# A fused attention and expert layer: the fourth row set turned inside the first key product, the second key part ahead of the first scores, and the first queries' rope on three engines

**Profiler page.** The page is one execution under the profiler, slowest core; times in us unless marked ns, Lnnn a source line. Parts: engine busy times, 40 slices in busy tenths (PEclk is TensorE's granted clock), DMA queues, the critical chain, the costliest instruction groups (busy, mean ns, idle before and its releaser), DMA issues.

```text
span 149.7 us, 3214 instructions; the slowest of 8 cores (148.3 to 149.7 us)
## 1 busy us (share of the span) xinstructions
PE 138.0 (92%) x1147; PEld 111.6 (75%) x1147; DVE 108.4 (72%) x332; ACT 90.4 (60%) x239; POOL 71.6 (48%) x82
## 2 busy tenths in 40 slices
PE   6988999988999989999997999999999999999960
PEld 4757888855798748876675679999988888787840
DVE  1786789985566686989899679628958254868783
ACT  3077578999675785688969372046685416473321
POOL 0274899999486553900354185410583032360221
PEclk9999999999999999999999999999999999999995
DMA  4899980550000000099600000230005200000034
GB/s 133 187 274 306 336 233 2 200 227 0 4 0 0 0 7 0 2 269 296 278 9 0 0 4 0 70 88 4 2 4 149 61 4 0 0 0 0 0 138 142
DMA packets 5487, 12.84 MB, mean 86 GB/s; under 512 B 1096, under 2 KB 2376, under 8 KB 5088
## 3 DMA queue, kind: packets, MB, share of 16 engines
q1 hardware_dynamic: 5328, 12.32, 26.6%
q0 software_dynamic: 144, 0.33, 0.8%
HBM read 11.58 MB, written 1.06 MB: 84 GB/s over the span
## 4 chain that ended last, share of the span: by engine, by line
PE 73%; DVE 9%; POOL 8%; DMA 3%; ACT 3%; issue 2%; SPq 1%; DVEq 0%; POOLq 0%
PE s_bank L652 12%; PE t_bank L680 11%; PE t_bank L652 6%; PE y_bank L544 5%; PE y_bank L680 4%; PE s_bank L506 4%; PE t_bank L515 4%; DMA x_meta_sb<-early 3%; POOL xn L1040 3%; PE t_bank L453 3%; PE t_bank L519 3%; PE t_bank L459 3%; PE t_bank L456 3%; PE y_bank L554 2%; PE y_bank L563 2%
## 5 line engine op out<-in xcount | busy, mean ns | idle before, releaser
L810 ACT ACTIVATE probs<-s_bank,neg_max 128x208 f32<-128x208 f32 x64 | 27.5, 448 | 8.9 <-DVE neg_max L1238 6.8
L1238 DVE CUSTOM_DVE_ANT_0 s_bank<-s_bank,mask_sb 128x208 f32<-128x208 f32 x64 | 22.4, 403 | 10.3 <-PE s_bank L506 10.1
L1119 POOL TENSOR_TENSOR wu_lo<-wu_raw,wu_hi 128x512 fp32r<-128x512 f32 x8 | 10.7, 1350 | 23.8 <-ACT wu_hi L756 15.3
L810 ACT ACTIVATION_READ_ACCUMULATOR probs<-s_bank,neg_max 128x1 f32 x64 | 14.0, 219 | 0.0
L652 PE MATMUL s_bank<-x2T_hi,wd_hi 128*128 128x256 f32 (+1 forms) x36 | 11.9, 330 | 0.0
L652 PE MATMUL s_bank<-x2T_lo,wd_hi 128*128 128x256 f32 (+1 forms) x36 | 11.5, 319 | 0.0
L652 PE MATMUL s_bank<-x2T_hi,wd_lo 128*128 128x256 f32 (+1 forms) x36 | 11.4, 318 | 0.0
L1229 DVE COPY pT_rest<-t_bank 80x512 f32<-80x512 f32 x16 | 10.8, 675 | 0.7 <-PE t_bank L519 0.7
L515 PEld LDWEIGHTS t_bank<-ident_sb,probs 128*128 128x128 f32 x64 | 6.7, 141 | 5.6 <-issue 5.6
L680 PE MATMUL t_bank<-wu_hi,h_hi 128*128 128x512 f32 x27 | 10.6, 394 | 0.2 <-DVE h_lo L1450 0.2
L1450 DVE TENSOR_TENSOR h_lo<-h_sb,h_hi 128x512 fp32r<-128x512 f32 x8 | 6.0, 756 | 6.7 <-ACT h_hi L756 6.6
(11 more groups left out here) (220 smaller groups left out, 403.6 us busy)
## 6 DMA issues: line engine op xcount, KB each, us to landing
wu_raw<-wu SPq DMA_DIRECT2D x1, 2304.0 KB, 14.6
w_raw<-early SPq DMA_DIRECT2D x6, 256.0 KB, 7.2
wd_raw<-wd SPq DMA_DIRECT2D x1, 1536.0 KB, 7.6
wo_raw_sb<-early SPq DMA_DIRECT2D x1, 1024.0 KB, 11.5
x_all<-early SPq DMA_DIRECT2D x3, 256.0 KB, 3.4
wd_raw<-wd SPq DMA_DIRECT2D x1, 768.0 KB, 6.3
comb_wide<-comb_rows_dram SPq DMA_DIRECT2D x3, 256.0 KB, 4.2
out_rows<-x_all SPq DMA_DIRECT2D x3, 256.0 KB, 2.0
```

Source lines behind the costliest of these rows:

```text
L810: nc.scalar.activation(probs[:, c % 2, g, :], s_bank[g][:, 0:WINDOW], ACT.Exp, bias=neg_max[:, c % 2, g:g + 1], scale=-1.0, accum_out=row_ ...
L1119: nc.gpsimd.tensor_tensor(wu_lo[:, e % BUFS, :], wu_raw[:, e, :], wu_hi[:, e % BUFS, :].bitcast(F32), ALU.subtract).then_inc(wu_lo_ready, 1)
L1238: nc.vector.tensor_tensor_reduce(out=s_bank[g][:, 0:WINDOW], in0=s_bank[g][:, 0:WINDOW], in1=mask_sb[:, c // REP, :], scale=-SCALE, scalar ...
```

**Starting point.**

| what | value |
|---|---|
| time, median of 3 | 151.26 us (150.85 to 152.03) |
| profiled execution, its own time | 151.5 us |
| its span, slowest core (core 0) | 149.7 us (cores: 148.3 to 149.7) |
| mean granted TensorE clock, by core | 0.990 to 1.000 |
| PE busy | 138.0 us, 92% of the span |
| DVE busy | 108.4 us, 72% |
| ACT busy | 90.4 us, 60% |
| POOL busy | 71.6 us, 48% |
| chain that ended last | PE 73%, DVE 9%, POOL 8%, DMA 3%, ACT 3% |

**Reference program.**

```python
x = x + layernorm(attention(layernorm(x)))   # x: 2 x 2048 x 512, float32
x = x + layernorm(experts(layernorm(x)))
# attention: 16 heads of 32, 4 key/value heads, window 128 and 16 meta keys
q, k = apply_rope(q, pos), apply_rope(k, pos)   # x * cos + rotate_half(x) * sin
scores = where(allowed, q @ k.T * scale, -inf)
y = softmax(scores) @ v @ Wo + bo
# experts: softmax router, top 2 of 8, weights renormalised
h = gelu(x @ wd[e].T + bd[e]) * combine[e]
out = sum_e(h @ wu[e].T + combine[e] * bu[e]) + shared_expert(x)
```

**Patch.** The transposes of set 3 go between the second and the third part of `keys(0)`'s product, where they stood behind it. Of the six products on `warm` among the first transposes three are left out. `keys(1)` moves from behind the first scores to ahead of them. The rope of the first queries (`q_first`) was four steps of VectorE in the PSUM bank; now ScalarE moves both tiles' rows out with the bias, GpSimd multiplies by the cosine, and VectorE swaps, multiplies by the sine and adds. ScalarE's copy of the second tile's rows in chunk 1 is left out for that. VectorE ropes the first keys in one go behind `xT_low(3)`, where `xT_low(3)` stood in the midst of it; variance and shift of set 3 are computed earlier, and `rsqrt_in(3)` stands ahead of the first `w_low` on GpSimd. The loads have another order.

```diff
--- before.py
+++ after.py
@@ -109,7 +109,7 @@
 
 def turns():
 
-    uses = [(("xT", 0), "t0"), (("xT", 1), "t1"), (("xT", 2), "t2"), (("k", 0), "s0"), (("xT", 3), "s2"),
+    uses = [(("xT", 0), "t0"), (("xT", 1), "t1"), (("xT", 2), "t2"), (("xT", 3), "s2"), (("k", 0), "s0"),
             (("q_first", 0), "y"), (("q", 1), "t0")]
     late = {0: [("k", 1), ("q", 2)],
             1: [("q", 3)],
...
@@ -309,7 +309,7 @@
             before = [u for u in ORDER[:at] if BANK_OF[u] == BANK_OF[use]]
             if use == ("vr", 0):
                 pe.wait_ge(q_first, 1)
-                pe.wait_ge(q_second_moved, 1)
+                pe.wait_ge(q_lead_moved, 1)
             elif before:
                 wait_emptied(pe, before[-1])
             if BANK_OF[use] == "y" and use[0] == "out":
...
@@ -366,14 +366,14 @@
             load("x_meta", x_meta[:, :], ld_meta)
             load("w_k", w_raw[:, K_PART, :, :], ld_w[K_PART])
             load("x1", x_all[:, 2, :], ld_x1)
+            load("w_q0", w_raw[:, Q_PART, :, :], ld_w[Q_PART])
             load("b_col", b_col[:, :, :], ld_bcol)
             load("cs0_0", cs[0][:, :, K_COLS[0]], ld_cs0[0])
-            load("w_q0", w_raw[:, Q_PART, :, :], ld_w[Q_PART])
             load("w_q1", w_raw[:, Q_PART + 1, :, :], ld_w[Q_PART + 1])
+            load("w_q2", w_raw[:, Q_PART + 2, :, :], ld_w[Q_PART + 2])
             load("mask_0", mask_sb[:, 0, :], ld_mask[0])
+            load("w_q3", w_raw[:, Q_PART + 3, :, :], ld_w[Q_PART + 3])
             load("cs0_1", cs[0][:, :, K_COLS[1]], ld_cs0[1])
-            load("w_q2", w_raw[:, Q_PART + 2, :, :], ld_w[Q_PART + 2])
-            load("w_q3", w_raw[:, Q_PART + 3, :, :], ld_w[Q_PART + 3])
             load("w_v", w_raw[:, V_PART, :, :], ld_w[V_PART])
             load("xb", x_all[:, 3:5, :], ld_xb)
             load("mask_1", mask_sb[:, 1:TILES, :], ld_mask[1])
...
@@ -428,7 +428,9 @@
                 return psum_of(use)
 
             def x_transposes(n):
-                bank = take("xT", n)
+                turn_rows(n, take("xT", n))
+
+            def turn_rows(n, bank):
                 pe.wait_ge(xn_ready[n], 1)
                 rows = rows_of(n)
                 for c in range(KC):
...
@@ -443,7 +445,7 @@
 
                 return lambda xT, c: tile_pairs(xT, Q_AT[group])[:, c, :, 0:P]
 
-            def projection(use, m, moving, n, newest):
+            def projection(use, m, moving, n, newest, next_rows=None):
 
                 bank = take(*use)
                 rows = bank[:, 0:n] if use[0] not in ("q", "q_first") else bank[:, 0:n].rearrange("p (i n) -> p i n", i=2)
...
@@ -454,6 +456,8 @@
                 pe.wait_ge(w_lo_ready[m], 1)
                 for c in range(KC):
                     nc.tensor.matmul(rows, w_lo[:, m, c, :], moving(xT_hi, c), start=False, stop=False)
+                if next_rows is not None:
+                    turn_rows(3, next_rows)
                 wait_emptied(pe, ("xT", newest))
                 for c in range(KC):
                     last = nc.tensor.matmul(rows, w_hi[:, m, c, :], moving(xT_lo, c), start=False, stop=(c == KC - 1))
...
@@ -463,7 +467,8 @@
                 cols = K_COLS[part]
                 if part == 2:
                     pe.wait_ge(meta_copied, 2)
-                projection(("k", part), K_PART, columns(cols), cols.stop - cols.start, K_SETS[part])
+                next_rows = None if part else take("xT", 3)
+                projection(("k", part), K_PART, columns(cols), cols.stop - cols.start, K_SETS[part], next_rows)
 
             def value_rows(group):
                 cols = GROUPS[group]
...
@@ -578,13 +583,15 @@
             pe.wait_ge(warm_set, 1)
             keep_busy(16)
             pe.wait_ge(ld_eye, 16)
-            for n in range(3):
-                x_transposes(n)
-                keep_busy(2)
+            x_transposes(0)
+            x_transposes(1)
+            keep_busy(2)
+            x_transposes(META_SET)
+            keep_busy(1)
             keys(0)
-            x_transposes(3)
             queries(0)
             queries(1)
+            keys(1)
 
             for c in SLOTS:
                 scores(c)
...
@@ -597,8 +604,6 @@
                     queries(5)
                 if c in OUT_LOW:
                     out_low(OUT_LOW.index(c))
-                if c == 0:
-                    keys(1)
                 if c < 2:
                     queries(c + 2)
                 if c == 2:
...
@@ -789,10 +794,10 @@
                     act.wait_ge(q_roped, n - 2)
                 nc.scalar.activation(q_rows[:, n % 2, :], psum_of(use)[:, 0:QCOLS], ACT.Identity, bias=b_col[:, 0, m:m + 1]).then_inc(emptied["q"], 1)
 
-            def empty_second_queries():
+            def empty_lead_queries():
                 use = ("q_first", 0)
                 wait_full(act, use)
-                nc.scalar.activation(q_second_rows[:, :], psum_of(use)[:, P:2 * P], ACT.Identity, bias=b_col[:, 0, Q_PART:Q_PART + 1]).then_inc(q_second_moved, 1)
+                nc.scalar.activation(q_lead_rows[:, :], psum_of(use)[:, 0:QCOLS], ACT.Identity, bias=b_col[:, 0, Q_PART:Q_PART + 1]).then_inc(q_lead_moved, 1)
 
             def empty_values(half):
                 blocks = slice(half * BLOCKS // 2, (half + 1) * BLOCKS // 2)
...
@@ -868,10 +873,11 @@
             w_high(Q_PART)
             xT_high(3)
             w_high(Q_PART + 1)
+            act.wait_ge(ld_bcol, 16)
+            empty_lead_queries()
             w_high(Q_PART + 2)
+            empty_queries(1)
             w_high(Q_PART + 3)
-            act.wait_ge(ld_bcol, 16)
-            empty_queries(1)
             w_high(V_PART)
 
             for c in SLOTS:
...
@@ -908,8 +914,6 @@
                     empty_p(c - 1)
                 if c in (2, 4):
                     wo_high(c // 4)
-                if c == 1:
-                    empty_second_queries()
                 if c == 13:
                     y_high(2)
                 for e in DOWN_SLOTS.get(c, []):
...
@@ -1029,10 +1033,17 @@
                     pool.wait_ge(loaded, 16)
                 rope(q_place(n), rows, swap, table[:, 0], table[:, 1], q_swapped, n, q_roped)
 
+            def scale_first_queries():
+                cols = slice(BLOCK_AT[0], BLOCK_AT[0] + P)
+                pool.wait_ge(q_lead_moved, 1)
+                for n in range(2):
+                    if cols.stop > K_COLS[n].start and cols.start < K_COLS[n].stop:
+                        pool.wait_ge(ld_cs0[n], 16)
+                nc.gpsimd.tensor_tensor(qT[:, 0, 0, 0:P], q_lead_rows[:, 0:P], cs[0][:, 0, cols], ALU.mult).then_inc(q_first_scaled, 1)
+
             def rope_second_queries():
                 cols = slice(BLOCK_AT[2], BLOCK_AT[2] + P)
-                pool.wait_ge(q_second_moved, 1)
-                rope(qT[:, 0, 0, P:2 * P], q_second_rows[:, :], q_second_swap[:, :], cs[0][:, 0, cols], cs[0][:, 1, cols], q_second_swapped, 1, q_second_roped)
+                rope(qT[:, 0, 0, P:2 * P], q_lead_rows[:, P:2 * P], q_lead_swap[:, P:2 * P], cs[0][:, 0, cols], cs[0][:, 1, cols], q_second_swapped, 1, q_second_roped)
 
             def normalise_in(n):
                 pool.wait_ge(rs_in, n + 1)
...
@@ -1059,10 +1070,11 @@
             rsqrt_in(0)
             rsqrt_in(1)
             rsqrt_in(2)
+            rsqrt_in(3)
             w_low(K_PART)
-            rsqrt_in(3)
             w_low(Q_PART)
             w_low(Q_PART + 1)
+            scale_first_queries()
             w_low(Q_PART + 2)
             rope_queries(1)
 
...
@@ -1178,10 +1190,6 @@
                 nc.vector.tensor_tensor(xT_place(xT_lo, n), xT_in_bank(n), xT_place(xT_hi, n).bitcast(F32), ALU.subtract).then_inc(emptied["xT"], 1)
 
             def rope_in_bank(use, m, out, cols, roped):
-                rope_begun(use, m, out, cols)
-                rope_ended(use, m, out, cols, roped)
-
-            def rope_begun(use, m, out, cols):
 
                 wait_full(dve, use)
                 x, table = psum_of(use)[:, 0:out.shape[1]], cs[0][:, :, cols]
...
@@ -1192,9 +1200,6 @@
                 steps.mark(nc.vector.scalar_tensor_tensor(out, x, b_col[:, 0, m:m + 1], table[:, 0, :], ALU.add, ALU.mult))
                 steps.wait()
                 steps.mark(nc.vector.stream_shuffle(x, x, SWAP))
-
-            def rope_ended(use, m, out, cols, roped):
-                x, table = psum_of(use)[:, 0:out.shape[1]], cs[0][:, :, cols]
                 steps.wait()
                 steps.mark(nc.vector.scalar_tensor_tensor(x, x, b_col[:, 1, m:m + 1], table[:, 1, :], ALU.add, ALU.mult))
                 steps.wait()
...
@@ -1202,11 +1207,18 @@
 
             def rope_first_queries():
                 cols = slice(BLOCK_AT[0], BLOCK_AT[0] + P)
-                rope_in_bank(("q_first", 0), Q_PART, qT[:, 0, 0, 0:P], cols, q_first)
+                swap = q_lead_swap[:, 0:P]
+                dve.wait_ge(q_lead_moved, 1)
+                steps.mark(nc.vector.stream_shuffle(swap, q_lead_rows[:, 0:P], SWAP))
+                steps.wait()
```

(26 more changed lines are left out.)

**Estimate beforehand.** Up to 34 us a relay was taken to bound the kernel: TensorE, then VectorE's and GpSimd's queues. 1.2 us won in front less 0.2 to 0.3 lost gave 0.9 to 1.0: 150.3 us, range 149.2 to 151.4 (8 in 10).

**After the run.** Change in run time: +0.61%.

| | before | after |
|---|---|---|
| time, median of 13 runs | 151.52 us (150.85 to 152.06) | 152.50 us (151.42 to 153.12) |
| ratio of after to before | | 1.0061, 95% interval 1.0042 to 1.0080 |
| span of the slowest core in the profile | 149.7 us | 150.9 us |
| mean span over all cores and runs | 148.96 us | 149.61 us |
| cores with a mean granted clock below 0.987 | 0 of 248 | 19 of 104 |

The change made the kernel slower by 0.6%: 0.9 us by the ratio, 1.0 us between the medians. The means in the last two rows run over all cores of the compared executions; before is that of the runs beside the first four experiments. In 11 of the 13 executions after, the slowest core is one of the 19.

A forecast was written before the change was run, and what follows sets the result against it.

The forecast's parts named there:

- a front 1.2 us earlier: Before the first query product: fewer fill products and earlier fourth transposes start that product 1.2 us sooner.
- The key product starts 0.5 us earlier, the first query product at 12.9 instead of 14.08.: TensorE's front: three fewer fill products give about 0.5 us; the fourth transposes' split, a 0.69 us wait, runs beneath low products.
- The first scores stay at about 17.2.: On TensorE: the second key part, about 1.4 us, comes ahead of the first scores and offsets the earlier query product.
- The second scores: On TensorE's side: about 1.3 us earlier, since the second key part leaves the queue behind the first scores.
- The 1.4 us of the second key part: On TensorE, now ahead of the first scores: three rounds like the 0.60 us transposes, about 1.4 us.
- GpSimd's row keeps its length; 0.2 to 0.3 us are lost in the queues.: From the swap at 21.73 to 34.19 us GpSimd's row stays as long; VectorE's and GpSimd's queues lose 0.2 to 0.3.
- what would be won: Behind the last normalisation, ending at 34.19 us, the chain is almost all TensorE, so time won ahead is kept.
- The named way to the other side: Late cosine table and biases, or a granted clock fall: first scores 1 us later, 152.2 us; slower by over 1%: 0.08.

The follow-up runs named there:

- the first four experiments: Changed kernel with old statistics order (1.0014), six fill products (1.0068), or first queries' rope back on VectorE (1.0047); kernel before with new statistics order alone (1.0017).

**Why the prediction was wrong.**

Forecast were 150.3 us, 0.6% faster, by a front 1.2 us earlier of which the helper engines would leave 0.9 to 1.0. Measured were 152.50 against 151.52 us, 0.6% slower (1.0042 to 1.0080). Two things went wrong: the win of the front wasn't there, and the new order of the statistics cost what the forecast hadn't counted.

**The main cause of the loss, which the forecast did not see.** The variance of the fourth row set (set 3) stands ahead of the meta rows' normalisation in VectorE's queue, and its rows hadn't landed: VectorE waits 0.8 to 1.6 us on every core, and the meta transposes and the first key product wait with it. On GpSimd the inverse root of that variance, too, stands ahead of the low split of the key weight. So the second third of the key product waits for the same rows by a second way, and this is the one that ends last: on all eight cores it starts 0.05 or 0.06 us after that split ends (12.22 after 12.16 on core 5, where the kernel before had the split done at 10.32). With this order on both engines put back the kernel took 151.65 us, ratio 1.0014 (0.9989 to 1.0039), which gives back 0.7 of the 0.9 us (the changed kernel has 1.0042 to 1.0080); this order alone in the kernel before cost 0.44 us in the mean span of the cores (149.40 against 148.96). In the kernel before the same variance started at 8.2 to 9.3 us without a wait on a transfer, behind the meta rows' normalisation. How the cost divides between the two engines wasn't measured by a run.

**"The key product starts 0.5 us earlier, the first query product at 12.9 instead of 14.08."** This is the step that failed. On the core that the forecast read, the query product started at 14.01, and over the six cores with full clock at 14.01 in the mean, against 13.66 over all cores before. Even with the statistics in the old order it came only 0.2 us earlier (4.66 us after the start of set 3's variance instead of 4.89), though the key product did start 0.4 us earlier. The forecast took the idle stretches of TensorE as what could be won. But the query product needs the high split of set 3's rows, the split needs their transposes, and these need the normalised rows. On core 5 of the kernel before the normalised rows were done at 12.19, the transposes started at 12.55 and the query product at 13.83: by moving the transposes forward at most 0.36 us could be won there, as long as the normalised rows come no earlier. The way from the transposes to the query product keeps its length on that core, 1.28 us before and 1.29 after (12.83 to 14.12), so putting products beneath the split fills a gap and doesn't shorten the way. With the old order of the statistics, the transposes in the midst of the key product waited 0.4 to 0.9 us for the rows on all cores but one whose clock fell, and the product that started at 9.82 ended at 12.77, where the same core in the kernel before ran it from 10.40 to 12.06.

The order of the loads may have worked against it too: the rows of set 3 landed 4.6 to 5.8 us after their issue before and 5.2 to 6.0 after, where the next transfer issued is a 256 KB weight instead of 6 KB of biases. Over all profiles it was 5.4 us in the mean with the old order (4.4 to 5.9) and 5.7 with the new (4.8 to 7.9); the order alone wasn't tried.

**"The first scores stay at about 17.2."** They came at 18.5 on the core of the forecast, and 1.2 to 3.0 us later than before over the cores. The second scores were to come 1.3 us earlier on TensorE's side; they came at 20.82 instead of 20.80 on that core, and up to 1.8 us later on the others. The 1.4 us of the second key part were right, the win that was to pay for it wasn't there. And it would not have been enough: the first queries' rope, now on three engines, ended as late as the key part, since VectorE's add of two SBUF operands took 1.25 us behind GpSimd's weight split, where the multiply of the same size just ahead of it took 0.29. With the key part put back behind the scores, the scores started no earlier (4.52 us after the query product in both) and the time rose to 154.87 us. With that and the rope and the statistics all put back, 4.0 us remained, VectorE's line of low split, key rope and query rope, against 3.2 before, where the key rope had begun ahead of the low split. So the parts hide one another's costs. The rope put back alone shows 0.1 us on the way to the last input transposes, the key part put back alone 2.4 us of loss, and yet the two together win 0.27 us in the mean span: with both in the excess over the kernel before was 0.17 us, with both out 0.44, each with the statistics in the old order.

**"GpSimd's row keeps its length; 0.2 to 0.3 us are lost in the queues."** The first half held: from GpSimd's first query rope to the end of its last normalisation core 5 took 16.3 us before and 16.4 after. Only the sizes were off: GpSimd's rope began 0.76 us later on that core instead of earlier, and from the query product to the last input transposes 0.5 us were lost, not 0.2 to 0.3. Everything behind those transposes kept its length (114.7 to 115.6 us over the cores before, 114.8 to 115.3 after), so what was lost ahead of them was lost in full, as the forecast had said of what would be won.

**The named way to the other side** was a late table of biases and cosines, or a fall of the granted clock, at a price of 1 us. It had the late piece wrong (it was the rows of set 3) but the clock right: 19 of 104 cores had a mean clock below 0.987, none of 248 before, and on the two cores whose profile shows it the clock stood at the lower level from about 12 to 16 us, which cost them 1.1 us each. Four fill products more in the gap took the falls away (1 of 72), yet the time stayed at 152.41 us, ratio 1.0068 (1.0038 to 1.0097), so that their part in the median remains open. The range of 149.2 to 151.4 us was too narrow for a forecast whose front had not been followed from the landing of its rows.

**What to carry to other kernels.**

Before an instruction moves forward in an engine's queue, look up when its input lands, not only whether the engine has room: in these queues, which took their work in order, a wait of 0.8 to 1.6 us moved in front of ready work delayed all of it, and on a second engine as well, where the follow-up step had been moved too. When a gap on one engine looks like a win, follow the way of the data instead: here it left 0.36 us where the gaps promised 1.2. When an operation is split over engines, look which GpSimd instruction may be running beside its two-input SBUF steps on VectorE (here one of 0.29 us by its size took 1.25). And undo parts together as well as alone: a part that looks harmless or helpful alone may only be filling the gap that another one made.

**What the runs showed of the hardware.**

The granted clock fell to 1.2 GHz on core 6 after TensorE had been idle for 1.37 us, with work on both sides of it (1.90 busy us of the 3.30 from 9.0 to 12.3), and on core 4 after 1.32 us; cores 3, 2 and 7 had gaps of 1.36, 1.28 and 1.29 us at the same place in the same program and kept 2.4 GHz. So the gap does not tell by itself which core falls. The fall was seen at 12.3 to 16 us, after TensorE had begun to work again, and cost 1.1 us to the last input transposes. Where a second gap, of 1.42 us, stood in front of the first scores, the clock fell on five more cores at 20 to 24 us. One transfer of 256 KB, issued at 3.0 to 3.1 us on every core, landed between 4.4 and 7.9 us later over the cores and profiles of this study.
